# A new order of work, weights of image 0 by tap column, merged small products and shorter statistics in a normalise-and-convolve kernel

## Chip, cores and metric

The kernel runs on the eight cores of one Trainium2 chip. Each core takes 4 of the 32 images (256 channels of 48 x 48 pixels, 32-bit) and works without the others. The time is the device time of the slowest core, in microseconds (us). Engines: PE is TensorE, DVE is VectorE, ACT is ScalarE, POOL is GpSimd, SP issues all DMAs.

## What is computed

Each image is group-normalised, goes through a block whose 3 x 3 depth-mixing weights depend on the image, and is added to its input:

```python
xn  = group_norm(x)                                        # 32 groups of 8 channels
f   = relu(Wc @ xn + bc)                                   # 256 -> 64 channels
g   = relu(mean_pixels(xn) @ Wc.T + bc) * Wkk + bkk        # 3 x 3 per channel
sk  = relu(Wc @ block_max(xn, 3 x 3 blocks) + bc)          # 3 x 3 per channel
dynW[o, c] = relu(Wck[o, 0] * g[c] + Wck[o, 1] * sk[c] + bck[o])
y   = conv3x3(f, dynW) + b_ad                              # 64 -> 64 channels
out = x + Wf @ y + bf                                      # 64 -> 256 channels
```

## The kernel before

A core holds its four images n in SBUF as `X[128, n, t, 2304]`: channel pair p, half t (0 or 1). An image goes through these steps, each a helper that every engine's program calls with the image's number.

- Statistics. Of a half, either ScalarE takes mean and variance in two passes (`own_mean` L448, `own_variance` L457), or VectorE takes six strips (`strip_stats`, L659) and joins them (L663). `STRIPPED` names the images whose half 1 goes by strips. TensorE sums the halves' means over groups (`group_means` L883), ScalarE turns them (`spread_square` L468 to L473), TensorE sums variances and squares (`group_squares` L894, L896), ScalarE takes the root (`deviation` L479, L482), and VectorE scales the projection's weights in four steps (`normalise` L702 to L708, result `wcn_t`).
- Block maxima: VectorE, `outer_maxima` L675 and `middle_maxima` L681, of each half.
- Projection: TensorE makes f in three chunks c of 8 row pairs (`project`, L936, 32-bit, PSUM banks 3 to 5). Even rows stand in lanes 0 to 63, odd rows in 64 to 127. ScalarE writes f's high 16-bit part (`f_high`, L513; image 0 by chunk, L505) and the full one (`f_full`, L522); GpSimd subtracts (`f_low`, L405). SP copies the high and low parts into `even_stack` and `odd_stack` (`stack_high`, `stack_low`, L295 to L302).
- The image's weights: `project_shift` L924 and `project_features` L911 (small products), `bias` L494 and L497 on ScalarE, `pooled_features` L714, `gain_part` L721, `weight_sums` (on GpSimd L396, L399, or on VectorE L731, L734, by `SUMS_ON_POOL`), `weights_high` L686 or, on ScalarE, L528, and `weights_low` L693. Taps stand by slot: 4 slots for each of the 3 tap columns kx, 12 x 64 numbers in a lane.
- Convolution: for each chunk three `conv_first` groups of three 128 x 384 products each (L954; kind 0 high f by high weights, kind 1 by low weights, kind 2 low f by high weights), then `conv_second`, twelve 64-column products, two at a time (L966). A chunk's sum stays in one PSUM bank, is copied out to `Y` (`y_out`, L539 or L746), and goes through `unit` (L982, 32-bit) for each output half t; VectorE adds bias and input (`unit`, L757) or ScalarE and GpSimd do (`hold` L552, `add_held` L421, by `BY_ACT`), and SP stores the piece (L308, L313).

`bias_products` (L857) gives the output bias and is what GpSimd's `output_weights` (L386) waits for. `keep_warm` (L850) issues matmuls of zeros, as many as `WARM` says at four places.

The order is written out by hand: each engine's program ends in a list of calls, and each engine goes through its list strictly in order, so whatever stands behind a waiting call waits as well. Units share two pairs of banks, as `IN_F_PAIR` says, and the matmuls of one wait until the unit before in that pair is added. Semaphores count finished steps; `take` and `small_bank_read` make TensorE wait until a PSUM bank has been read.

## Time and profile before

| | |
|---|---|
| median of 3 runs | 106.62 us (106.57 to 106.88) |
| the profiled execution | 107.13 us |
| its span, slowest core (core 4) | 105.3 us |
| spans of the eight cores | 103.7 to 105.3 us |
| granted TensorE clock, mean of each core | 0.988 to 1.000 |
| TensorE busy | 93.1 us (88%) |
| VectorE busy | 79.2 us (75%) |
| ScalarE busy | 51.5 us (49%) |
| GpSimd busy | 30.4 us (29%) |
| DMA queue | 22.02 MB, 65.2% of 16 engines |

The span runs from the first to the last instruction on one core; the time of an execution is longer by what lies around it, 1.8 us here. Busy shares are averages over a start in which TensorE mostly waits or keeps warm and a long middle in which it works; where the time goes is read by stage, from the chain of waits and the windows. A matmul record is one pass; a 32-bit matmul leaves two records, a 16-bit one leaves one.

### The profile page before, as it was taken

Reading aid. Unit: us, or ns where it says so; the run is one execution under the profiler, and the core shown is the slowest. Engines: PE = TensorE matmul, PEld = TensorE weight load, DVE = VectorE, ACT = ScalarE, POOL = GpSimd, SP = SyncE. Lnnn points to the kernel's source line nnn. Section 1 sums busy time; section 2 is a strip of 40 time slices with the busy share of each in tenths; the row PEclk is TensorE's granted clock in tenths of the full one; section 3 lists DMA queues with packets and bytes.
Section 4 is the critical chain, followed back from the end, with each engine's and each line's share of the span. In section 5 each row is a group of like instructions: output and inputs, shape, how many; then the busy total and the mean of one; then the engine's idle time right before and its main releaser. Section 6 shows DMA issues by size and latency. Waiting matters only on the chain.

```text
span 105.3 us, 1795 instructions; the slowest of 8 cores (103.7 to 105.3 us)
## 1 busy us (share of the span) xinstructions
PE 93.1 (88%) x664; PEld 46.1 (44%) x664; DVE 79.2 (75%) x132; ACT 51.5 (49%) x93; POOL 30.4 (29%) x30
## 2 busy tenths in 40 slices
PE   0399999996988999999999999999999699999830
PEld 0344545483544556434265444754245343534310
DVE  0377687969995999999914999958499786645680
ACT  5004934899997987689478942400066000010100
POOL 7304970049270005406057800000007900000000
PEclk9999999999999999999999999999999999999998
DMA  3969999999259935058973551633666058773765
GB/s 53 198 210 266 316 363 322 329 339 329 114 138 185 322 74 130 21 126 217 398 300 123 131 131 71 234 149 149 269 251 208 0 125 307 296 304 149 299 239 209
DMA packets 6183, 22.12 MB, mean 210 GB/s; under 512 B 672, under 2 KB 928, under 8 KB 5280
## 3 DMA queue, kind: packets, MB, share of 16 engines
q1 hardware_dynamic: 6176, 22.02, 65.2%
q8 instruction: 5, 0.08, 0.3%
q14 instruction: 2, 0.02, 0.0%
HBM read 9.81 MB, written 9.44 MB: 183 GB/s over the span
## 4 chain that ended last, share of the span: by engine, by line
PE 56%; DMA 21%; ACT 10%; SPq 3%; issue 2%; POOL 2%; DVE 2%; DVEq 1%; ACTq 0%
PE ps L982 19%; PE ps L954 15%; DMA X<-x 15%; PE ps L966 12%; PE ps L936 8%; DMA odd_stack<-f_lo 7%; ACT unused L448 4%; POOL f_lo L405 2%; ACT unused L457 2%; DVE X L757 2%; PE ps L911 2%; ACT f_hi L505 1%; ACT f L522 1%; SPq L321 1%; SPq L322 1%
## 5 line engine op out<-in xcount | busy, mean ns | idle before, releaser
L757 DVE SCALAR_TENSOR_TENSOR X<-ps,out_bias,X 128x384 f32<-128x384 f32 x44 | 24.6, 610 | 8.8 <-PE ps L982 8.8
L982 PE MATMUL ps<-Y,const 64*128 64x384 f32 x96 | 21.3, 528 | 2.0 <-issue 0.9
L936 PE MATMUL ps<-X,wcn_t 128*64 128x384 f32 x96 | 17.9, 494 | 0.2 <-DVE wcn_t L708 0.2
L448 ACT ACTIVATE unused<-X 128x2304 bf16<-128x2304 f32 x6 | 12.7, 2118 | 9.3 <-DMA X<-x 9.2
L850 PE MATMUL ps<-f_hi 128*32 128x448 f16 x68 | 15.3, 384 | 0.0
L539 ACT ACTIVATE Y<-ps 128x384 f32<-128x384 f32 x8 | 3.8, 490 | 21.3 <-PE ps L966 21.3
L675 DVE TENSOR_REDUCE feats<-X 128x6 f32<-128x1536 f32 x8 | 13.8, 1740 | 0.4 <-DMA X<-x 0.4
L405 POOL TENSOR_TENSOR f_lo<-f,f_hi 128x1152 f16<-128x1152 f32 x4 | 10.1, 2518 | 12.2 <-ACT f L522 12.2
L457 ACT ACTIVATE unused<-X,shift 128x2304 bf16<-128x2304 f32 x6 | 13.3, 2211 | 0.0
L982 PEld LDWEIGHTS ps<-Y,const 64*128 64x128 f32 x96 | 7.7, 185 | 10.8 <-issue 10.1
L421 POOL TENSOR_TENSOR X<-X,held 128x768 f32<-128x768 f32 x2 | 3.6, 1816 | 24.2 <-ACT held L552 24.2
L936 PEld LDWEIGHTS ps<-X,wcn_t 128*64 128x64 f32 x96 | 7.3, 136 | 6.8 <-issue 5.3
L850 PEld LDWEIGHTS ps<-f_hi 128*32 128x32 f16 x68 | 6.8, 104 | 6.9 <-issue 2.0
L966 PE MATMUL ps<-even_stack,dyn_hi 128*64 128x384 f16 x36 | 8.0, 332 | 0.2 <-DMA odd_stack<-f_lo 0.2
L513 ACT ACTIVATE f_hi<-ps,f_bias 128x1152 f16<-128x1152 f32 x3 | 3.7, 1226 | 9.2 <-PE ps L936 9.2
L966 PE MATMUL ps<-odd_stack,dyn_hi 128*64 128x384 f16 x36 | 8.0, 332 | 0.0
L966 PE MATMUL ps<-even_stack,dyn_lo 128*64 128x384 f16 x36 | 7.9, 328 | 0.0
L966 PE MATMUL ps<-odd_stack,dyn_lo 128*64 128x384 f16 x36 | 7.9, 328 | 0.0
L954 PE MATMUL ps<-f_hi,dyn_hi 128*128 128x384 f16 x36 | 7.5, 330 | 0.0
L954 PE MATMUL ps<-f_hi,dyn_lo 128*128 128x384 f16 x36 | 7.3, 330 | 0.0
L954 PE MATMUL ps<-f_lo,dyn_hi 128*128 128x384 f16 x36 | 7.3, 329 | 0.0
L681 DVE TENSOR_REDUCE feats<-X 128x3 f32<-128x768 f32 x8 | 7.3, 944 | 0.0
(93 smaller groups left out, 119.4 us busy)
## 6 DMA issues: line engine op xcount, KB each, us to landing
X<-x SPq DMA_DIRECT2D x7, 1152.0 KB, 15.3
out<-X SPq DMA_DIRECT2D x9, 768.0 KB, 4.3
out<-X SPq DMA_DIRECT2D x6, 384.0 KB, 2.4
X<-x SPq DMA_DIRECT2D x2, 576.0 KB, 11.2
even_stack<-f_hi SPq DMA_DIRECT2D x4, 169.0 KB, 2.6
odd_stack<-f_hi SPq DMA_DIRECT2D x4, 169.0 KB, 2.7
even_stack<-f_lo SPq DMA_DIRECT2D x4, 169.0 KB, 2.6
odd_stack<-f_lo SPq DMA_DIRECT2D x4, 169.0 KB, 3.6
```

What stands on the lines that cost most here:

```text
L405: nc.gpsimd.tensor_tensor(f_lo[inner], f32[:, n % 2], f_hi[inner], ALU.subtract) \
L448: nc.scalar.activation(unused[:], X[:, n, t, :], ACT.Identity, scale=1.0 / PIX, accum_out=feats[:, n, t, MEAN:MEAN + 1]).then_inc(act_mean, 1)
L457: nc.scalar.activation(unused[:], X[:, n, t, :], ACT.Square, scale=1.0 / SIDE, bias=shift[:, n, t:t + 1], accum_out=feats[:, n, t, VAR:VAR ...
L539: nc.scalar.activation(Y[:, n, CPIX * c:CPIX * (c + 1)], ps[:, conv_bank(n, c), 0:CPIX], ACT.Identity).then_inc(y_ready[n][c], 1)
L675: nc.vector.tensor_reduce(found[:, 0:K:K - 1], blocks[:, 0:K:K - 1], AX.XY, ALU.max).then_inc(maxima[n], 1)
L681: nc.vector.tensor_reduce(found[:, 1], blocks[:, 1], AX.XY, ALU.max).then_inc(maxima[n], 1)
L757: ins = nc.vector.scalar_tensor_tensor(out=rows, in0=ps[:, bank + q, 0:CPIX].rearrange("p (r w) -> p r w", w=SIDE), scalar=out_bias[:, t:t ...
L850: nc.tensor.matmul(ps[0:CM // 2, 1, 0:BANK - CM], zeros, f_hi[:, LAST, 0:1, 0:CM // 2].to_broadcast([P, (BANK - CM) // (CM // 2), CM // 2] ...
L936: mm = nc.tensor.matmul(ps[CM * h:CM * (h + 1), F_BANK + c, 0:CPIX], wcn_t[:, n, t, :], rows_of(n, t, c)[:, h], start=(t == 0), stop=(t == ...
L954: nc.tensor.matmul(ps[:, conv_bank(n, c), 0:CPIX], w[:, n, kx, 0:2, :].rearrange("p s o -> p (s o)"), f[:, n, r:r + CROWS, kx:kx + SIDE], ...
L966: mm = nc.tensor.matmul(ps[rows, conv_bank(n, c), 0:CPIX], w[:, n, kx, slot, :], f[:, n, r + CROWS * c:r + CROWS * (c + 1), kx:kx + SIDE], ...
L982: nc.tensor.matmul(ps[:, bank + q, 0:CPIX], wft[lanes, t, :], Y[lanes, n, CPIX * c:CPIX * (c + 1)], start=True, stop=True).then_inc(out_mm, 1)
```

## The change

Nothing of what is computed changes. The parts:

1. Statistics with one column. `group_means` and `group_squares` sum the two halves in PSUM (two matmuls with one column in place of one with two), `spread_square` and `deviation` lose the small instruction that summed them, and the root reads PSUM. `normalise` has five steps instead of four, one of which reads PSUM.
2. Merged features. `project_both` makes the shift and the nine pooled features of images 1 to 3 in 4 matmuls of 11 columns; before, `project_shift` had 4 and `project_features` 8. `pooled_features` puts them into slots with three small instructions instead of one.
3. Image 0's weights by tap column: sums, high and low parts one column at a time, all on VectorE, and TensorE's products of high f by them one tap at a time (`conv_tap`).
4. Image 0's half 1 is loaded in three pieces instead of two.
5. A new order on every engine, with new tables. GpSimd makes the weight sums of images 1, 2 and 3 and the low weights of image 2; the two held adds go, and VectorE does these units. Image 1's half 1 goes by strips instead of image 2's. The low-part copies of image 0 are issued ahead of both loads of image 3, and those ahead of image 1's copies.

```diff
-WARM = (46, 4, 10, 8)
+WARM = (46, 3, 7, 3)
...
-        STRIPPED = (0, 2)
+        STRIPPED = (0, 1)
...
-        BY_ACT = [(0, 0, 0), (1, 2, 0)]
-        SUMS_ON_POOL = [0, 2]
-        SUMS_ON_DVE = [1, 3]
-        LOW_ON_POOL = []
+        BY_ACT = []
+        SUMS_ON_POOL = [1, 2, 3]
+        SUMS_ON_DVE = []
+        LOW_ON_POOL = [2]
...
+            stack_low(0)
             load(3, 0)
-            stack_low(0)
+            load(3, 1)
             stack_high(1)
             stack_low(1)
-            load(3, 1)
...
-                var, std, r0, e, scale = (norm[:, n, q:q + 1] for q in range(5))
+                r0, e, half, scale, std = (norm[:, n, q:q + 1] for q in range(5))
...
-                nc.vector.tensor_scalar(e, var, r0, r0, ALU.mult, ALU.mult).then_inc(norm_step, 1)
-                dve.wait_ge(norm_step, at + 2)
-                nc.vector.tensor_scalar(scale, e, -0.5, 1.5, ALU.mult, ALU.add).then_inc(norm_step, 1)
+                nc.vector.tensor_scalar(e, group_variance(n), EPS, r0, ALU.add, ALU.mult).then_inc(norm_step, 1)
+                nc.vector.tensor_scalar(half, r0, -0.5, None, ALU.mult).then_inc(norm_step, 1)
                 dve.wait_ge(norm_step, at + 3)
+                nc.vector.tensor_scalar(scale, e, half, 1.5, ALU.mult, ALU.add).then_inc(norm_step, 1)
...
+            def weight_sums_of_column(kx):
+
+                dve.wait_ge(relu_ready, POOLED_STEPS)
+                dve.wait_ge(gain_sum, 1)
...
+                nc.vector.tensor_tensor(b, w1, s, ALU.mult).then_inc(part_step, 1)
+                dve.wait_ge(part_step, kx + 1)
+                nc.vector.tensor_tensor(a, a, b, ALU.add).then_inc(part_sum, 1)
...
+            def project_both(n):
+
+                pe.wait_ge(maxima[n], 4)
+                pe.wait_ge(neg_ready, n + 1)
+                mm = project_columns(n, slice(0, MEAN + 1))
+                mm.then_inc(shift_mm, 1)
+                small_read[0] = (relu_ready, POOLED_STEPS * (n + 1))
...
+            def conv_tap(c, kind, kx):
...
+                pe.wait_ge((dyn_hi_ready, dyn_lo_ready)[kind][0], kx + 1)
...
                 if kind == 2:
                     pe.wait_ge(f_lo_ready[n], 1)
+                    pe.wait_ge(dyn_hi_ready[n], K if n == 0 else 1)
```

What the new order does to the instructions is shown at three places. In the changed kernel lines have new numbers: L404 and L407 are the weight sums on GpSimd, L413 `f_low`, L420 low weights, L761 and L763 the sum of a column, L768 and L774 its high and low part, L706 to L713 `normalise`, L1025 `conv_tap`, L1012 `conv_first`, L1037 `conv_second`, L993 `project`, L962 the small products.

GpSimd, from the output weights to its end, before:

```order
L386 TENSOR_SCALAR const<-const,bnd 128x256
L396 TENSOR_TENSOR dyn_b<-const,pooled 128x768
L399 TENSOR_TENSOR dyn_a<-dyn_a,dyn_b 128x768
L405 TENSOR_TENSOR f_lo<-f,f_hi 128x24x48 x2
L421 TENSOR_TENSOR X<-X,held 128x768
L396 TENSOR_TENSOR dyn_b<-const,pooled 128x768
L399 TENSOR_TENSOR dyn_a<-dyn_a,dyn_b 128x768
L405 TENSOR_TENSOR f_lo<-f,f_hi 128x24x48
L421 TENSOR_TENSOR X<-X,held 128x768
L405 TENSOR_TENSOR f_lo<-f,f_hi 128x24x48
```

and in the change:

```order
L394 TENSOR_SCALAR const<-const,bnd 128x256
L413 TENSOR_TENSOR f_lo<-f,f_hi 128x24x48 x2
L404 TENSOR_TENSOR dyn_b<-const,pooled 128x768
L407 TENSOR_TENSOR dyn_a<-dyn_a,dyn_b 128x768
L404 TENSOR_TENSOR dyn_b<-const,pooled 128x768
L407 TENSOR_TENSOR dyn_a<-dyn_a,dyn_b 128x768
L413 TENSOR_TENSOR f_lo<-f,f_hi 128x24x48
L420 TENSOR_TENSOR dyn_lo<-dyn_b,dyn_hi 128x768
L413 TENSOR_TENSOR f_lo<-f,f_hi 128x24x48
L404 TENSOR_TENSOR dyn_b<-const,pooled 128x768
L407 TENSOR_TENSOR dyn_a<-dyn_a,dyn_b 128x768
```

The sums of image 0, ahead of all f_lo before, are gone from GpSimd, the held adds too; the sums of image 1 stand behind its f_lo, image 2's next to them, and image 3's at the end.

VectorE, from image 0's high weights to image 1's normalisation, before:

```order
L686 TENSOR_SCALAR dyn_hi<-dyn_a 128x768
L681 TENSOR_REDUCE feats<-X 128x3
L693 SCALAR_TENSOR_TENSOR dyn_lo<-dyn_a,dyn_hi 128x768
L681 TENSOR_REDUCE feats<-X 128x3 x2
L659 BN_STATS strips<-X 128x6
L702 RECIPROCAL norm<-norm 128x1
L704 TENSOR_SCALAR norm<-norm 128x1
L706 TENSOR_SCALAR norm<-norm 128x1
L708 TENSOR_SCALAR wcn_t<-const,norm 128x128
```

and in the change, from the second group of strips on:

```order
L662 BN_STATS strips<-X 128x6
L768 TENSOR_SCALAR dyn_hi<-dyn_a 128x256 x2
L774 SCALAR_TENSOR_TENSOR dyn_lo<-dyn_a,dyn_hi 128x256
L662 BN_STATS strips<-X 128x6 x4
L666 BN_AGGR feats<-strips 128x2
L774 SCALAR_TENSOR_TENSOR dyn_lo<-dyn_a,dyn_hi 128x256
L761 TENSOR_TENSOR dyn_b<-const,pooled 128x256
L763 TENSOR_TENSOR dyn_a<-dyn_a,dyn_b 128x256
L768 TENSOR_SCALAR dyn_hi<-dyn_a 128x256
L774 SCALAR_TENSOR_TENSOR dyn_lo<-dyn_a,dyn_hi 128x256
L706 RECIPROCAL norm<-norm 128x1
L708 TENSOR_SCALAR norm<-ps,norm 128x1
```

Image 0's weights are spread over three columns with four strips and the join of image 1 between, and the whole of column 2 stands ahead of image 1's normalisation.

TensorE, from image 0's last projection to image 1's, before:

```order
L936 MATMUL ps<-X,wcn_t 64x384 x8
L883 MATMUL ps<-feats,const 64x2 x2
L850 MATMUL ps<-f_hi 32x448 x8
L954 MATMUL ps<-f_hi,dyn_hi 128x384 x9
L954 MATMUL ps<-f_hi,dyn_lo 128x384 x9
L894 MATMUL ps<-feats,const 64x2
L896 MATMUL ps<-spread,const 64x2
L894 MATMUL ps<-feats,const 64x2
L896 MATMUL ps<-spread,const 64x2
L954 MATMUL ps<-f_lo,dyn_hi 128x384 x9
```

and in the change:

```order
L993 MATMUL ps<-X,wcn_t 64x384 x4
L901 MATMUL ps<-f_hi 32x448 x3
L1025 MATMUL ps<-f_hi,dyn_hi 128x384 x4
L1025 MATMUL ps<-f_hi,dyn_lo 128x384 x3
L1025 MATMUL ps<-f_hi,dyn_hi 128x384 x2
L908 MATMUL ps<-const 128x1 x2
L935 MATMUL ps<-feats,const 64x1 x4
L1025 MATMUL ps<-f_hi,dyn_lo 128x384 x2
L947 MATMUL ps<-feats,const 64x1 x2
L950 MATMUL ps<-spread,const 64x1 x2
L947 MATMUL ps<-feats,const 64x1 x2
L950 MATMUL ps<-spread,const 64x1 x2
```

The bias products (L908) stood ahead of the features of image 0 (L857, two rows above the first shown) and now stand behind nine taps; the means of image 1 (L935) follow them.

## Rows read from the trace of the kernel before

**Rows 1.** the chain that ended last, in order of time: start, us, what

```profile
32.30 6.88 DMA odd_stack<-f_lo
...
82.15 0.88 issue
```

**Rows 2.** windows of core 4: stretch, busy us (count) by engine, clock, DMA

```profile
42.60:98.10 55.50, 54.21 (x393) 25.40 (x391) 43.24 (x66) 21.84 (x39) 12.87 (x7) 1.00 0.55 189
98.10:105.30 7.20, 2.59 (x14) 0.91 (x12) 3.41 (x7) 0.49 (x1) 0.00 (x0) 0.95 0.68 268
```

**Rows 3.** the same chain, TensorE's pieces: start, us, line, matmul records

```profile
40.61 2.10 PE ps L966 x24
...
50.74 1.44 PE ps L936 x8
...
52.79 0.82 PE ps L911 x16
53.61 0.60 PE ps L954 x3
...
61.33 1.59 PE ps L954 x9
62.92 0.22 PE ps L894 x4
63.14 0.12 PE ps L896 x4
...
66.38 0.23 PE ps L924 x8
...
68.92 1.49 PE ps L982 x8
...
71.27 0.92 PE ps L982 x4
...
92.62 0.85 PE ps L982 x4
```

**Rows 4.** the timeline of VectorE: start, us, instruction

```profile
18.88 0.35 DVE L708 TENSOR_SCALAR wcn_t<-const,norm 128x128 f32<-128x128 f32 x1
...
27.10 0.56 DVE L686 TENSOR_SCALAR dyn_hi<-dyn_a 128x768 f16<-128x768 f32 x1
...
40.35 0.96 DVE L734 TENSOR_TENSOR dyn_a<-dyn_a,dyn_b 128x768 f32<-128x768 f32 x1
41.34 2.47 DVE L686 TENSOR_SCALAR dyn_hi<-dyn_a 128x768 f16<-128x768 f32 x1
...
58.81 2.33 DVE L693 SCALAR_TENSOR_TENSOR dyn_lo<-dyn_a,dyn_hi 128x768 f16<-128x768 f32 x1
```

**Rows 5.** the timeline of GpSimd

```profile
21.83 0.56 POOL L386 TENSOR_SCALAR const<-const,bnd 128x256 f32<-128x256 f32 x1 [6.55 <-PE ps L857]
...
40.72 2.68 POOL L405 TENSOR_TENSOR f_lo<-f,f_hi 128x1152 f16<-128x1152 f32 x1 [8.95 <-ACT f L522]
...
53.95 1.49 POOL L396 TENSOR_TENSOR dyn_b<-const,pooled 128x768 f32<-128x768 f32 x1 [3.88 <-DVE pooled L714]
55.53 1.82 POOL L399 TENSOR_TENSOR dyn_a<-dyn_a,dyn_b 128x768 f32<-128x768 f32 x1
58.10 2.23 POOL L405 TENSOR_TENSOR f_lo<-f,f_hi 128x1152 f16<-128x1152 f32 x1 [0.75 <-ACT f L522]
```

**Rows 6.** groups by line and form: out<-in xcount, busy us, mean ns, idle before

```profile
L675 DVE TENSOR_REDUCE feats<-X 128x6 f32<-128x1536 f32 x8 | 13.8, 1740 | 0.4 <-DMA X<-x 0.4
L457 ACT ACTIVATE unused<-X,shift 128x2304 bf16<-128x2304 f32 x6 | 13.3, 2211 | 0.0
...
L681 DVE TENSOR_REDUCE feats<-X 128x3 f32<-128x768 f32 x8 | 7.3, 944 | 0.0
...
L659 DVE BATCH_NORM_STATS2 strips<-X 128x6 f32<-128x384 f32 x12 | 5.9, 548 | 1.4 <-DMA X<-x 1.4
...
L513 ACT ACTIVATE f_hi<-ps,f_bias 128x1152 f16<-128x1152 f32 x3 | 3.7, 1226 | 9.2 <-PE ps L936 9.2
```

More of the change, by code:

```diff
@@ L146, in build @@
         eps = sb("eps", [P, 1])
-        shares = sb("shares", [P, 2 * HALVES])
         ones = sb("ones", [P, P])
@@ L177, in build @@
         loaded = [[sem(f"loaded_{n}_{t}") for t in range(HALVES)] for n in range(N)]
-        first_rows = sem("first_rows")
+        pieces = [sem(f"piece_{k}") for k in range(PIECES - 1)] + [loaded[0][1]]
         stacked = [sem(f"stacked_{n}") for n in range(N)]
@@ L317, in _ @@
             load(0, 0)
-            for s, sem_in in enumerate((first_rows, loaded[0][1])):
-                rows = slice(PIX // 2 * s, PIX // 2 * (s + 1))
+            for s, sem_in in enumerate(pieces):
+                rows = slice(PIX // PIECES * s, PIX // PIECES * (s + 1))
                 sp.dma_start(X[:, 0, 1, rows], xd[0, :, 1, rows]).then_inc(sem_in, 16)
@@ L803, in _ @@
+            normalise(3)
+            unit(0, 0, 1)
+            unit(0, 0, 0)
+            outer_maxima(3, 1)
             unit(1, 0, 1)
+            gain_part(3)
+            pooled_features(3)
             unit(1, 0, 0)
-            normalise(3)
-            unit(0, 1, 0)
-            outer_maxima(3, 1)
-            unit(0, 1, 1)
+            unit(2, 2, 0)
+            unit(1, 2, 1)
+            unit(1, 2, 0)
+            unit(2, 2, 1)
+            unit(1, 1, 1)
+            y_out(2, 1)
+            unit(1, 1, 0)
@@ L898, in group_squares, with project_columns @@
+                    for t in range(HALVES):
+                        mm = nc.tensor.matmul(group_variance(n)[lanes], gsum[lanes, :], spread[lanes, n, t:t + 1],
+                                              start=False, stop=(t == HALVES - 1))
                 mm.then_inc(squares_mm, 1)
-                small_read[0] = (var_ready, n + 1)
-            def project_features(n):
+                small_read[0] = (wcn_ready, n + 1)
+            def project_columns(n, columns):
                 pe.wait_ge(wcn_ready, n + 1)
-                pe.wait_ge(maxima[n], 4)
@@ L905, in project_features @@
                 small_bank_read()
-                for h, rows in ((0, EVEN_ROWS), (1, ODD_ROWS)):
-                    for at, taken in ((0, slice(rows[0], rows[1] + 1)), (2, slice(0, K, K - 1))):
-                        for t in range(HALVES):
-                            moving = feats[:, n, t, 0:TAPS].rearrange("p (g l) -> p g l", l=K)[:, taken]
-                            mm = nc.tensor.matmul(projected(n)[CM * h:CM * (h + 1), K * at:K * (at + 2)],
-                                                  wcn_t[:, n, t, :], moving,
-                                                  start=(t == 0), stop=(t == HALVES - 1))
@@ L957, in conv_first @@
                                      start=(kind == 0 and kx == 0), stop=False)
+            def conv_tap(c, kind, kx):
+                if kind == 0:
+                    pe.wait_ge(f_hi_ready, CHUNKS - c)
+                    if kx == 0:
+                        take(conv_bank(0, c), (y_ready[0][c], 1))
+                pe.wait_ge((dyn_hi_ready, dyn_lo_ready)[kind][0], kx + 1)
+                r = 1 + CROWS * c
+                nc.tensor.matmul(ps[:, conv_bank(0, c), 0:CPIX],
+                                 (dyn_hi, dyn_lo)[kind][:, 0, kx, 0:2, :].rearrange("p s o -> p (s o)"),
+                                 f_hi[:, 0, r:r + CROWS, kx:kx + SIDE],
+                                 start=(kind == 0 and kx == 0), stop=False)
             def conv_second(n, c):
@@ L1019, in _ @@
-            group_squares(2)
+            group_means(2)
+            conv_second(0, 0)
+            group_squares(2)
+            unit(0, 2, 1)
+            unit(0, 1, 1)
+            project_both(2)
+            project(2, 2)
+            project(2, 1)
+            project(2, 0)
+            unit(0, 1, 0)
+            conv_first(1, 0, 0)
+            conv_first(1, 0, 2)
+            conv_first(1, 0, 1)
+            group_means(3)
+            conv_second(1, 0)
+            unit(0, 2, 0)
+            group_squares(3)
@@ new lines, in _ @@
+            conv_first(1, 2, 0)
+            conv_first(2, 2, 0)
+            conv_first(1, 2, 1)
+            conv_first(1, 2, 2)
+            unit(0, 0, 1)
+            unit(0, 0, 0)
+            conv_second(1, 2)
+            project(3, 2)
+            project(3, 1)
+            project(3, 0)
+            unit(1, 0, 1)
+            project_both(3)
+            conv_first(2, 2, 2)
+            conv_first(2, 2, 1)
+            conv_first(2, 1, 0)
+            conv_second(2, 2)
+            unit(1, 0, 0)
```

398 lines of the change are left out of this document (202 added, 196 removed).

## Prediction

> **What bounds the kernel now.** I read the table of cores first: 103.7 to 105.3 us, a granted clock of 0.988 or more everywhere, so all cores do the same and one of them may stand for all. The chain that ended last comes next, since it says what the end hangs on in each stretch. It has three stages. To 42.7 us it goes by loads, statistics and image 0's chain, and near its end by a low-part copy that took 6.88 us to land, up to 39.2 [rows 1]. From 42.7 to 98.1 it is TensorE almost alone; the windows show 54.2 us busy of 55.5, so about 1.3 us idle, 0.88 of them in one wait after image 2's last second-tap products [rows 1, 2]. From 98.1 to the end, 7.2 us, run the last three output units, their adds and the last store [rows 2]. So a gain has to come from TensorE's own work, from its few waits, or from an earlier start of the second stage.
>
> The other engines matter where TensorE waits for them. The timelines of VectorE and GpSimd show one thing that the busy shares hide: they hold each other up. VectorE's high weights of image 1 took 2.47 us at 41.34, though the same operation took 0.56 at 27.10, and ended with GpSimd's f_lo at 43.4; its low weights of image 2 took 2.33 us at 58.81 behind the f_lo that began at 58.10. An add of two SBUF operands (0.96 us at 40.35), begun first, was not stretched, and the f_lo behind it was, to 2.68 from 2.23 [rows 4, 5]. Whoever begins first holds the other for the whole instruction.
>
> **Image 0's chain: +0.7 us.** The single-column statistics put two more matmuls into the product of means and four into that of squares, some 0.1 and 0.25 us by the 0.22 + 0.12 us of today's four matmuls of squares [rows 3]. Against that one small ScalarE instruction per image goes, with its accumulator read, and VectorE gets one small step more. I let these cancel; between all of the added and none of the removed (+0.5) and the reverse (-0.3) nothing else changes sign. So the scaled weights, ready at 19.2 (18.88 + 0.35) [rows 4], stay about there. Cutting image 0's second half into three loads can make its strips a little earlier, but the means stand behind 46 warm-up matmuls that are not fewer: 0.
>
> From there VectorE does outer maxima (1.74), middle maxima (0.94) [rows 6], the gain part, three small ReLUs and the columns. A product or sum on a third of the weights is put at 0.42 us (a third of the 0.96 for all of them [rows 4] and a fixed part), a high column at 0.3. A strip is 0.49 from start to start (0.548 of its own [rows 6], overlapped). Columns 0 and 1 then have their high weights at about 26.1 and 26.4, against 27.7 for all of image 0 now, and TensorE does nine taps and the bias products by 28.3. GpSimd's output weights wait for those: 28.4 to 29.0 (0.56 [rows 5]), then its f_lo. VectorE by then has done the strips of image 1, which ScalarE did before, and stands at low column 1, a two-operand instruction; it goes first at 29.0, f_lo runs 29.4 to 31.6, and **column 2's product, next on VectorE, waits those 2.2 us**. High column 2 comes at 32.8, low at 33.2, and only then image 1's normalisation, queued behind: scaled weights at 34.45 against 33.8 now. Queued behind it on TensorE are projections (1.44 alone, about 4.1 for three in a row [rows 3]), the merged product (0.35), six taps (1.1), and the three second-tap groups (1.05 each by [rows 3]) with a small product between: 43.4, against 42.7. The late copy is gone: the low parts of image 0 are issued ahead of image 3's loads and land near 35, four microseconds before they are wanted. But it only hid work that now ends later for another reason.
>
> **TensorE's own work from there: -2.5 us.** Count the stretches of 16-bit products between 32-bit ones, from the first output unit to the last second tap: 20 now, 12 in the new order. A stretch of three costs 0.60, where three inside nine cost 0.53 or less (1.59), and after it a unit costs 0.85, where one behind a 32-bit product costs 0.745 (1.49 for two) [rows 3]. With the marginal 0.50 of a longer stretch a turn is 0.2 us: 8 x 0.2 = 1.6. The projections, units and taps are otherwise the same in number. The merged product: today features 0.82 + shift 0.23 to 0.34, for images 2 and 3 some 2.2 us; then two of 0.35 (eight records, as the shift has now): -1.5. The statistics' additional matmuls give back 2 x 0.25 and 0.12: +0.6 [rows 3]. So -0.9.
>
> **Waits in that stage: -1.6, +2.1 us.** Today's 1.3 us idle goes, as the units that made it (0.92 instead of 0.85 after a wait, four or five times, 0.3 us [rows 3]) stand elsewhere. New ones, walked by the same rows:
> Image 1's low features wait on ScalarE: shift product 38.9, bias and gain 0.6, high 1.2 and full 1.2 [rows 6], 41.8. VectorE's gain part of image 1 begins at 41.6 and holds f_lo back to 42.6, so it ends at 44.85, with the sums of image 1 behind it. Normalisation of image 2 begins at 44.3. Its last step, on 128x128 in SBUF, meets the sums' product (1.49 [rows 5]) and ends at 46.7 instead of 45.6; projection 2 waits for it: +1.1. The low weights of image 1 wait behind gain part 2, itself behind GpSimd's next product: +0.4. ScalarE's four passes over image 3 (2.2 each [rows 6], and 0.2 for each read) end at 54.5, and image 3's mean is wanted at 53.9: +0.6. Beyond 55 us I find none: sums of image 2 (55.2), f_lo 2 (60.3), low weights 2 (65), f_lo 3 (72.6), sums 3 (76) are each there 2 us or more before TensorE asks, image 3's low weights at 86.9 against 87.1. The held adds of GpSimd (3.6 us) and VectorE's sums of images 1 and 3 go; four more halves of units (0.61 each) come to VectorE, in places where it waits for TensorE today.
>
> **The end: 0.** A unit finished before the last second tap, then three, in alternating banks, as now: 7.2 us.
>
> **Sum.** +0.7 - 1.6 - 0.9 - 1.6 + 2.1 = -1.3 us. The profiled execution took 107.13 us (span 105.3, 1.8 around it), so 105.8; it stands 0.5 above the median 106.62, so the median becomes **105.3 us**. What a measurement of this kernel can tell from no change is 0.3%, 106.3 to 106.9. The unknown prices: a column's sum or product, bounded by 0.32 (a third of the whole one) and 0.96 (the whole one), of which three stand on the path (column 2's two and low column 2): -0.3 to +1.6; taken near the third. The merged product, bounded by 0.23 and 0.82, twice: -0.2, +0.9.
>
> **Rivals.**
> *The small steps collide too (slower).* The rows have no one-column VectorE step under a GpSimd operation: all four normalisations of today fall where GpSimd is idle. If a 128x1 step on SBUF is held as the 128x768 ones were, normalisation 2 alternates with GpSimd: half at 44.9, the sums' product to 46.5, scale at 46.5, the sums' add (1.82 [rows 5]) to 48.6, scaled weights at 48.9 in place of 46.7. TensorE has nothing else queued: +2.2, **107.5 us**. It decides if the sums' product starts before the scale step. For it: the two start within half a microsecond of each other in my walk. Against: nothing shows that so small a step is held. The Trainium skill ("SBUF — State Buffer", Who interferes with whom) says that an instruction with two SBUF inputs, and a tensor_scalar in a two-port mode, take the pair of ports that GpSimd uses, exclusively; "VectorE: DVE Perf Modes" (Mode 2×_2P) lets a single-source instruction with equal outermost sizes into that mode. The trace agrees for the large ones; for one column no run here shows it.
> *f_lo 1 before gain part 1 (no change).* I have them 0.2 us apart. The other way round the gain part ends at 45.0, the outer maxima behind it at 46.7, normalisation 2 at 48.0: +1.3, **106.6 us**.
> *No collision in image 0's chain (faster).* If f_lo 0 begins after column 2's product, scaled weights 1 come at 32.7: -1.8, **103.5 us**. It needs GpSimd's output weights 0.8 us later, or VectorE 0.8 us earlier.
> *The clock falls (slower).* Only 3 warm-ups remain before the taps instead of 8, and I see some 5 us idle between 24.8 and 34.5. The granted clock was 1.00 in each window of the busy part, and 0.95 in the last 7.2 us, where TensorE was busy 2.6 [rows 2]. At 1.2 GHz for projection 1 the 4 us become about 6: **107.3 us**.
>
> **Chances.** Forecast 0.46 (its own range 104.3 to 106.2), small steps 0.20, f_lo first 0.13, no collision 0.14, clock 0.07. Faster 0.60, same 0.13, slower 0.27. Range 103.3 to 107.5: it reaches to the fast rival and to the slowest one's time, and leaves out what lies beyond either, some 2 in 10.
>
> **What would show it.** Right: a product of column 2 (L761) near 2.6 us, ending with f_lo 0; high column 0 at 26; scaled weights 1 at 34 to 35 (L713); image 0's last second tap near 43.4; 12 stretches of 16-bit products after it, TensorE idle about 2 us, most before projection 2; last second tap near 96.8, then 7.2 us. Wrong: one-column steps of 0.5 us or more (L709, L711), TensorE waiting over 2 us before projection 2 or for low weights of image 3, a granted clock below 0.95 before 90 us, or a tail longer than 7.5.

## Result and profile after

The change makes the kernel slower: 117.72 us (median of four runs, 117.35 to 117.86) against 106.68 us (106.57 to 106.88), a ratio of 1.102, 95% interval 1.099 to 1.106. The forecast was 105.3 us, range 103.3 to 107.5: wrong in sign and by 12 us. The profiled execution took 117.62 us, its slowest core 115.8.

The table of cores is again the first thing to read. Columns: span, mean granted clock.

```profile
core 0: 115.7 us, clock 0.832
core 1: 115.1 us, clock 0.841
core 2: 115.6 us, clock 0.834
core 3: 115.8 us, clock 0.833
core 4: 114.3 us, clock 0.838
...
core 7: 115.7 us, clock 0.833
```

No core of the kernel before was below 0.988. The windows of core 3 say when the clock went (stretch, its length, busy us and count of PE, PEld, DVE, ACT, POOL, granted clock, DMA share, GB/s):

```profile
20.00:22.00 2.00, 2.00 (x20) 1.18 (x20) 2.00 (x2) 1.94 (x6) 0.00 (x0) 1.00 1.05 346
22.00:24.00 2.00, 2.00 (x22) 1.13 (x18) 1.94 (x6) 2.00 (x4) 0.00 (x0) 1.00 0.90 332
24.00:26.00 2.00, 1.29 (x7) 0.22 (x3) 1.93 (x6) 1.94 (x4) 0.00 (x0) 0.81 0.76 266
34.00:36.00 2.00, 2.00 (x9) 0.67 (x8) 2.00 (x3) 1.91 (x2) 0.00 (x0) 0.50 1.06 231
36.00:38.00 2.00, 2.00 (x10) 0.78 (x8) 2.00 (x3) 1.94 (x4) 0.00 (x0) 0.60 1.00 300
46.70:107.90 61.20, 60.58 (x381) 28.56 (x379) 40.15 (x73) 19.17 (x29) 16.55 (x9) 0.81 0.44 152
107.90:115.80 7.90, 2.90 (x13) 1.03 (x12) 3.45 (x7) 0.49 (x1) 0.00 (x0) 0.68 0.63 246
```

There are two falls. One, to 0.81, comes at 24 us and lasts to the tail; it lies between the two levels of 1.2 and 2.4 GHz. The other, to 0.50 (1.2 GHz), takes some three microseconds at 34 to 37, after a stretch in which TensorE had little to do. The stages add up to the loss: image 0's last second tap ends at 46.7 (42.7 before), from there to the last second tap it takes 61.2 us (55.4, [rows 2]), and the tail 7.9 (7.2): +4.0 + 5.8 + 0.7 = 10.5 us of span. TensorE is busy 60.6 of those 61.2 us, so the loss of the middle is no wait. One unit's matmul shows roughly what 0.81 costs: L1053, the unit, took 603 ns a record; the same unit took 528 before. The forecast's 53.4 us (96.8 less 43.4) times 603/528 are 61.0. The factor is an estimate only: in the chain of waits two units in a row took 1.80 us (at 64.25) against 1.49 [rows 3], 1.21 times. The same order of work at full clock took 52.8 us for this stretch in a later run (core 0 of e12), so the clock cost some 8 of the 61.2 us.

What TensorE did before the fall, from its timeline of core 3 (start, us, instruction):

```profile
19.85 0.41 PE L962 MATMUL ps<-feats,wcn_t 128*64 128x2 f32 x8 [0.23 <-DVE wcn_t L713]
20.07 2.82 PE L993 MATMUL ps<-X,wcn_t 128*64 128x384 f32 x16
22.68 0.41 PE L962 MATMUL ps<-feats,wcn_t 128*64 128x9 f32 x8
22.89 1.61 PE L993 MATMUL ps<-X,wcn_t 128*64 128x384 f32 x8
24.43 0.86 PE L901 MATMUL ps<-f_hi 128*32 128x448 f16 x3
26.71 0.95 PE L1025 MATMUL ps<-f_hi,dyn_hi 128*128 128x384 f16 x4 [1.42 <-DVE dyn_hi L768]
...
35.23 5.76 PE L993 MATMUL ps<-X,wcn_t 128*64 128x384 f32 x24
```

Image 0's three projections stand in a row with only the 0.41 us of features in it, because the bias products (0.6 us) have moved behind them. The last of them ends at 24.5; the clock has been down since about 24.0. Projection 1 at 35.23 took 5.76 us for its 24 records, partly at 0.50.

VectorE and GpSimd went as forecast, as their timelines show:

```profile
30.56 2.20 DVE L768 TENSOR_SCALAR dyn_hi<-dyn_a 128x256 f16<-128x256 f32 x1
...
33.89 0.35 DVE L713 TENSOR_SCALAR wcn_t<-const,norm 128x128 f32<-128x128 f32 x1
...
48.17 0.22 DVE L708 TENSOR_SCALAR norm<-ps,norm 128x1 f32<-128x1 f32 x1
48.31 0.15 DVE L709 TENSOR_SCALAR norm<-norm 128x1 f32<-128x1 f32 x1
48.49 0.21 DVE L711 TENSOR_SCALAR norm<-norm 128x1 f32<-128x1 f32 x1
48.74 1.07 DVE L713 TENSOR_SCALAR wcn_t<-const,norm 128x128 f32<-128x128 f32 x1
```

```profile
30.23 2.38 POOL L413 TENSOR_TENSOR f_lo<-f,f_hi 128x1152 f16<-128x1152 f32 x1
...
47.91 1.81 POOL L407 TENSOR_TENSOR dyn_a<-dyn_a,dyn_b 128x768 f32<-128x768 f32 x1
```

A column 2 operation is held by f_lo 0 (here its high part, which the forecast had as its product), scaled weights 1 begin at 33.9, and scaled weights 2 (L713) take 1.07 us under the sums' add. The one-column steps L708 to L711 run under the same add in 0.15 to 0.22 us, close to the 0.15 to 0.27 us of the kernel before: the slower rival, which wanted them held, is refuted.

### The profile page after: what moved, and what is told of

The parts are those of the page before. It is cut to its first block, busy times and chain, and to the rows that moved or that the text cites. A ratio compares the mean times of both kernels' runs of the same rounds, so it can differ in the third digit from the quotient of the medians.

```text
span 115.8 us, 1787 instructions; the slowest of 8 cores (114.3 to 115.8 us)
## 1 busy us (share of the span) xinstructions
PE 103.1 (89%) x647; PEld 49.9 (43%) x647; DVE 80.0 (69%) x154; ACT 48.4 (42%) x73; POOL 31.2 (27%) x31
## 4 chain that ended last, share of the span: by engine, by line
PE 77%; DVE 14%; issue 2%; DMA 2%; DVEq 0%; ACT 0%; ACTq 0%
PE ps L1053 17%; PE ps L1012 16%; PE ps L1037 13%; PE ps L993 13%; PE ps L901 10%; DVE strips L662 2%; DMA const<-consts 2%; DVE dyn_hi L768 2%; DVE X L799 2%; DVE feats L679 2%; PE ps L1025 1%; PE ps L947 1%; PE ps L950 1%; DVE wcn_t L713 1%; DVE dyn_b L761 1%
## 5 line engine op out<-in xcount | busy, mean ns | idle before, releaser
L799 DVE SCALAR_TENSOR_TENSOR X<-ps,out_bias,X 128x384 f32<-128x384 f32 x48 | 26.6, 610 | 14.3 <-PE ps L1053 14.2
L1053 PE MATMUL ps<-Y,const 64*128 64x384 f32 x96 | 23.4, 603 | 0.7 <-DVE X L799 0.7
L993 PE MATMUL ps<-X,wcn_t 128*64 128x384 f32 x96 | 20.1, 570 | 0.0
L413 POOL TENSOR_TENSOR f_lo<-f,f_hi 128x1152 f16<-128x1152 f32 x4 | 9.1, 2266 | 20.7 <-ACT f L527 20.7
L1053 PEld LDWEIGHTS ps<-Y,const 64*128 64x128 f32 x96 | 8.9, 213 | 10.8 <-issue 10.8
L993 PEld LDWEIGHTS ps<-X,wcn_t 128*64 128x64 f32 x96 | 8.2, 158 | 9.0 <-issue 7.8
L1012 PE MATMUL ps<-f_lo,dyn_hi 128*128 128x384 f16 x36 | 8.7, 372 | 1.0 <-DVE dyn_hi L768 1.0
L1037 PE MATMUL ps<-odd_stack,dyn_hi 128*64 128x384 f16 x36 | 9.4, 375 | 0.0
L1037 PE MATMUL ps<-even_stack,dyn_hi 128*64 128x384 f16 x36 | 9.4, 375 | 0.0
L1037 PE MATMUL ps<-even_stack,dyn_lo 128*64 128x384 f16 x36 | 9.2, 370 | 0.0
L1037 PE MATMUL ps<-odd_stack,dyn_lo 128*64 128x384 f16 x36 | 9.2, 370 | 0.0
L788 DVE COPY Y<-ps 128x384 f32<-128x384 f32 x5 | 2.8, 555 | 6.5 <-PE ps L1037 6.5
L1012 PE MATMUL ps<-f_hi,dyn_lo 128*128 128x384 f16 x27 | 6.7, 370 | 0.0
L1012 PE MATMUL ps<-f_hi,dyn_hi 128*128 128x384 f16 x27 | 6.5, 370 | 0.0
L407 POOL TENSOR_TENSOR dyn_a<-dyn_a,dyn_b 128x768 f32<-128x768 f32 x3 | 6.0, 2006 | 1.1 <-DVE dyn_a L734 1.0
```

The lines of the kernel that those rows point to most:

```text
L407: nc.gpsimd.tensor_tensor(a, a, b, ALU.add).then_inc(dyn_sum[n], 1)
L413: nc.gpsimd.tensor_tensor(f_lo[inner], f32[:, n % 2], f_hi[inner], ALU.subtract) \
L799: ins = nc.vector.scalar_tensor_tensor(out=rows, in0=ps[:, bank + q, 0:CPIX].rearrange("p (r w) -> p r w", w=SIDE), scalar=out_bias[:, t:t ...
L993: mm = nc.tensor.matmul(ps[CM * h:CM * (h + 1), F_BANK + c, 0:CPIX], wcn_t[:, n, t, :], rows_of(n, t, c)[:, h], start=(t == 0), stop=(t == ...
L1012: nc.tensor.matmul(ps[:, conv_bank(n, c), 0:CPIX], w[:, n, kx, 0:2, :].rearrange("p s o -> p (s o)"), f[:, n, r:r + CROWS, kx:kx + SIDE], ...
L1037: mm = nc.tensor.matmul(ps[rows, conv_bank(n, c), 0:CPIX], w[:, n, kx, slot, :], f[:, n, r + CROWS * c:r + CROWS * (c + 1), kx:kx + SIDE], ...
```

## Experiments

Theory A: the row of projections brings the fall to 0.81. Rivals: fewer warm-up matmuls bring it (theory B), or something else of the new order does (theory D), such as the idle stretch behind the row. Theory F is about the other fall: idle stretches bring the dip to 0.50. The five groups of runs (e1 to e4, e5 to e8, e9 to e12, e13 to e16, e17 and e18) ran on four chips, the first and the last on the same, each beside runs of the kernel before; on the chip of the second group that kernel itself took 115.7 to 116.6 us in six of seven runs, with two, four or six cores near 0.85, so there only kernels of the group are compared, and by their clocks. Every fall below is dated by windows of half a microsecond.

### e1, the bias products back in the row

```diff
 project(0, 2)
+bias_products()
 project(0, 1)
```
(and taken out behind the taps)

> The changed kernel with the bias products moved back between image 0's first and second projection (0.6 us of small matmuls there, none behind the taps). In the changed kernel the granted clock of every core falls from 1.00 to 0.81 between 22.7 and 24.3 us, some 4 us after image 0's projections begin, and stays there to 108 us. Theory A, the projections in an unbroken row bring the fall: the clock stays at 1.00 through the long middle as before, and the time is 104 to 107 us. Theory B, the fewer warm-ups ahead of them do, or D, something else of the new order (what VectorE, ScalarE and the DMAs do at the same time): still 0.81 and 116 to 118 us. Beside the clock GpSimd's output weights come at 21.5 instead of 29.4, so its f_lo 0 comes earlier too.

110.99 us (110.61 to 112.11), above the 104 to 107 of theory A. No 0.81 on any core. But GpSimd's output weights and f_lo 0 follow the bias products; on core 0 f_lo 0 began at 25.9, held VectorE's high columns 0 and 1 (L768, 2.51 us for both), and TensorE idled 3.65 us; the dip to 0.50 began between 28 and 31 us and on three cores lasted to 40 or 41. Moving the bias products had a reason, then; what they also did in the old place was to part the projections.

### e2, warm-ups as before

`WARM = (46, 4, 10, 3)` in place of `(46, 3, 7, 3)`.

> The changed kernel with 4 and 10 warm-up matmuls of zeros ahead of image 0's projections, as before the change, instead of 3 and 7; the 0.2 us in which TensorE idles ahead of the first projection is filled. Theory B, the warm-ups matter: clock 1.00 after 25 us, 104 to 107 us. Theories A and D: the clock falls to 0.81 near 24 us all the same, 117 to 118 us.

118.92 us, clock 0.824 to 0.842, 0.81 from 24 us. The warm-ups ahead of the row are not the cause.

### e3, the kernel before with the row

```diff
 project(0, 2)
-bias_products()
 project_features(0)
 project(0, 1)
 project(0, 0)
+bias_products()
```
(`project_features(0)` now stands behind `project(0, 1)`)

> The kernel before with only its bias products moved, from between the first and second projection of image 0 to behind the third, so that the three projections follow one another with only the features' small matmuls between. Theory A: its clock falls to 0.81 near 24 us too, and it takes 114 to 118 us. Theories B and D: the clock stays at 1.00, and it takes 106.5 to 107.5 us, within 1 us of the kernel before.

122.09 us (121.06 and 123.11), against 107.22 for the kernel before and 114 to 118 expected. Two calls moved, not one: the features (0.7 to 0.8 us) now stand between the second and third projection. In the profiled run die 0 fell at 23 to 24 us, and die 1 did not:

```profile
core 0: 119.2 us, clock 0.835
core 1: 117.2 us, clock 0.850
...
core 4: 107.1 us, clock 0.999
...
core 6: 106.9 us, clock 1.000
```

The program is the same on all, so the row is worth 0 or 12 us from core to core. The cores that kept their clock took some 2 us more than in the kernel before (106.8 to 107.1 against 103.9 to 105.4), so that part of the loss is not the fall. In the other run cores 2, 3, 6 and 7 stood at 0.83: neighbouring cores (0/1, 2/3, 4/5, 6/7) fall together. So the row can bring the fall without anything else of the change; whether the late bias products or the row do it in this kernel is settled by e8.

### e4, zeros between the projections; e13, half as many

```diff
 project(0, 2)
+keep_warm(4)
 project(0, 1)
```

> The changed kernel with four warm-up matmuls of zeros (0.8 us) between image 0's first and second projection, the bias products where the change has them. Theory A in the form that any break of the row does: clock 1.00, 105 to 107 us. Theory A in the form that only idle or small products help, B and D: 0.81 and 117 to 119 us.

109.22 us, no 0.81 anywhere, clocks 0.952 to 0.981. The time missed the 105 to 107 of theory A: the dip to 0.50 is left. e11 is the same kernel on another chip:

> e4 once more, the same kernel, on the chip of this group, timed. If the break inside image 0's row is what keeps the clock up: no 0.81 before 40 us, 108.5 to 110 us. Rival (the first chip was lenient; on another one the dip's rest doesn't save it): 0.81 after image 0's or image 1's projections, 114 to 118.

110.47 us (ratio 1.031, interval 1.026 to 1.035), a little above expected, and no 0.81 in its profile either. e13 has two zeros instead of four:

> The change with two zero matmuls (0.37 to 0.4 us) instead of four between image 0's second and third projection, and nothing else. Four of them kept all eight cores at 1.00 at 24 us in both groups. If the size of the pause matters and 0.4 us is too little (the small products of the features, 0.41 us in the same row, did not help): 0.81 from 23 to 25 us on some or all pairs of cores, 115 to 119. If any pause between the first two projections will do: as e4, 109 to 111.

(The edit stands between the first and the second projection, as in e4; the text above calls them second and third.) 108.55 us, 24 us passed at 1.00 on every core: some 0.4 us of zeros between the first two projections do what 0.41 us of small products between the last two did not. Place and kind of work differ at once here, so which of the two counts is not shown. That the break itself keeps the clock at 24 us is well supported: in the twelve profiled runs of the change with zeros there (e4, e5, e7 and e10 to e18), no core of 96 fell at 24 us; in the three without any break (the change, e2 and e6) all 24 did. But in e13 cores 0 and 1 now fell to 0.81 at 53 us and cores 0 to 3 at 67.5, each time for about four microseconds, where images 2 and 3 have their rows.

### e5 and e6, the idle stretches filled

e5 is e4 with 6, 4 and 7 more zero matmuls ahead of image 0's taps by column, of image 1's means and of image 0's products of low f; e6 has such a fill (9, 3 and 6 more) and no pause in the row.

> The change with a few zero matmuls between image 0's second and third projection (as in e4) and, added here, more zero matmuls in the idle stretches between 24.8 and 34 us (ahead of image 0's high columns, ahead of image 1's means and ahead of image 0's first taps), so that TensorE has no stretch of over a microsecond without work before projection 1. Theory A (the unbroken row of three projections brings the clock of 0.81) together with theory F (the idle stretch alone brings the dip to 0.50 at 32 to 39 us): granted clock 1.00 from 8 to 100 us on all cores, projection 1 about 4.1 us instead of 5.4, span some 1.3 to 2.5 us shorter than e4, time 106.0 to 108.0 against 109.2. If the working of the prediction is right at full clock, the time is then 105.3 to 106.5. Rival (the dip has nothing to do with idleness): dip stays at 0.50, time 109 to 110.

> The change with zero matmuls in the idle stretches between 24.8 and 34 us only, and none inside the row of three projections. Theory A: the granted clock falls to 0.81 at 23 to 25 us as in the change and stays there; the dip to 0.50 is gone; time 114.5 to 117. Rival (the idle stretch after the row is what brings 0.81): clock 1.00, time 105 to 108.

e6: 118.0 us, 1 us above expected, 0.81 from 23 to 25 on, so the idle stretch behind the row is not its cause. The dip stayed on cores 0, 1, 5 and 6 and was gone on the other four, so theory F was right for half of them. e5: 117.39 us, wrong for my theory as it stood. The dip was gone and 24 us was passed at 1.00, but all cores fell between 39.1 and 40.5 us. The windows of its core 3:

```profile
36.00:38.00 2.00, 2.00 (x14) 1.00 0.51 143
38.00:40.00 2.00, 2.00 (x20) 0.98 0.94 249
40.00:42.00 2.00, 2.00 (x17) 0.81 1.08 286
42.00:100.00 58.00, 56.99 (x373) 0.81 0.47 163
```

and its timeline:

```profile
35.74 4.09 PE L1002 MATMUL ps<-X,wcn_t 128*64 128x384 f32 x24
```

That is image 1's row of three. In e4 (on another chip) the dip lay over it and it did no harm; e11 and e12 below repeat the pair on one chip. Two hazards of opposite sign: an idle stretch costs a dip, and a row that comes at full clock can cost the rest of the run.

### e7, column 2 ahead of the strips; e8, e3 with zeros in the row

e7 is e5 with VectorE's column 2 of image 0 ahead of image 1's four strips. Its fill is also placed otherwise: 10 and 2 zeros where e5 has 4 and 7.

> e5 with VectorE's column 2 of image 0 (sum and high part) put ahead of the four strips of image 1's input, so that its high part doesn't run beside f_lo 0. Expected if the held column 2 (2.2 us) is on the path: the first taps end 0.5 to 1.5 us earlier than in e5, time 0.3 to 1.5 us below e5. Rival: the strips (0.55 to 0.6 us each) come later by as much and the means and projection 1 with them, time as e5 or up to 1 us above.

> e3 (the kernel before with its bias products behind the third projection, 122 us) with four zero matmuls between its first and second projection. Theory A: clock 1.00 on all cores, time 106.5 to 108. Rival (it is the late place of the bias products, not the row): clock 0.81 on at least one die, time 115 to 122.

e7 took 118.06 us and fell at 40 us as e5 did, so only what lies ahead of that can be compared. The hold is gone: column 2's product took 0.42 us at 28.00 on core 0, where e5's took 2.44, and f_lo 0 ran 2.23 us alone. Yet scaled weights 1 began 15.4 us after image 0's first projection (15.1 in e5), as the strips came later by as much. So the 2.2 us are real but moving column 2 gains nothing. e8 took 113.91 us in its one run, above the 106.5 to 108 expected, with no 0.81, on the chip where the kernel before mostly lost 9 us. So the late bias products alone do not bring the fall. Part of its time is a long dip to 0.50 at 30 to 37, since TensorE had nothing to do there:

```profile
28.00:30.00 2.00, 0.45 (x3) 1.00 0.53 134
30.00:32.00 2.00, 0.00 (x0) 0.71 0.43 99
32.00:34.00 2.00, 0.63 (x3) 0.50 0.91 286
```

### e9 to e12, another chip

> The kernel before, unchanged, for its profile on the chip of this group of runs: on the chip of the last group most of its runs lost 9 us on two or four cores. If the cause is the same as in the change, those cores show a granted clock of 0.81 from within a few microseconds of a stretch of three projections (24 or 41 us) to the end, time 115 to 117; on a chip like the first, 1.00 and 107.

> e5 (zeros in image 0's row of projections and in the idle stretches) with four zero matmuls between the first and the second projection of images 1, 2 and 3 too. e5 fell to 0.81 at 39.6 to 40.8 us, 4 to 5 us after projection 1 began. Theory A2 (any unbroken row of three projections that follows a full stretch of work can bring 0.81, and a pause of 0.6 us inside it prevents it): clock 1.00 to the end, time 105.5 to 108.5, and below e5 in this group wherever e5 falls. Rival (it is the sum of the work over some longer stretch, not the row; the filled stretch from 8 to 40 us is what tips it): 0.81 from 39 to 45 us as in e5, time 116 to 119.

> e5 once more, the same kernel, beside e10 and e11 on one chip. If the fill is what brought 0.81 at 40 us: it falls here again, 116 to 118. If the chip did: on a lenient chip it stays at 1.00, 106 to 108.

e9, the kernel before: 106.88 us in the profiled run, 1.00 throughout; the other run 115.98, with cores 4 and 5 at 0.85 and 6 and 7 at 0.93. So the kernel before isn't immune, and a chip differs from the next. e10, with a pause in each image's row, showed no 0.81 in its profile, nor a mean clock below 0.965 in four runs, and took 112.35 us (ratio 1.050, interval 1.046 to 1.053), above the 105.5 to 108.5 expected: its five cores without a dip spanned 106.1 to 108.2, against 104.0 to 105.3 for those of e12, so three more pauses cost some 2.5 us, and core 3 had two dips. e12, the same kernel as e5, took 117.18 us; in each of its three runs one pair of cores had a mean clock below 0.87. In the profiled one (116.72) only cores 4 and 5 fell (39.5 us). Cores 6 and 7 had the 0.50 dip and did not fall; cores 0 to 3 had neither:

```profile
core 0: 104.0 us, clock 0.999
...
core 2: 105.3 us, clock 0.988
...
core 4: 114.6 us, clock 0.869
core 5: 114.9 us, clock 0.869
```

Core 0 is the change's own order of work at full clock. Beside e12, e10 differs only in its pauses in images 1 to 3, and none of its cores in four runs was below 0.965; that is the evidence for image 1's row. It holds for long falls only, as one of four microseconds lowers a mean clock by less than 0.01.

### e14 to e16, how much of a pause

e14 is e5 with image 1's small products behind its first projection, e15 is e10 with pauses in images 0 and 1 only, e16 is e15 with two zeros where it has four.

> e5 with image 1's small products (L971, 0.43 us) moved from behind its three projections to between the first and the second: a pause that costs nothing. If 0.4 us of small products are enough of a pause ahead of the later projections: clock 1.00 at 40 us on all cores, 105.5 to 107.5. If not, as e5: 0.81 from 39 to 41 us on some or all pairs, 115 to 118.

> e10 with the four zeros inside image 1's projections kept and those in images 2 and 3 left out. e10 never showed 0.81, but its third and fourth image paid 0.7 us each and core 3 had a second dip at 50 to 55. If a pause in the first two images is enough: clock 1.00 but for the dip at 31 to 35 us on a few cores, slowest core 105.5 to 108, time 107 to 109. If a later row can bring 0.81 too (images 2 and 3): 0.81 from 50 or 65 us.

> e15 with two zeros where it has four, and two more ahead of image 0's last projection: pauses of 0.4 us. If short pauses in several places do as well as a long one: no 0.81, slowest core 105.0 to 107, 106.5 to 108.5. If each has to be 0.7 us: 0.81 from 24 or 40 us, 114 to 118.

Medians of 111.2, 110.55 and 109.88 us, all slower than the 106.7 of the kernel before and above what was expected. In all three profiled runs all cores passed 40 us at 1.00 where e5 had fallen on every core of one chip and two of another. e14's pause was not free, against what I expected: the small products waited 1.56 us for VectorE's features, so it shows a pause of 2 us. All three fell later, in pairs, at images 2 and 3, some for 4 us and some until 83 to 85; in one run each of e14 and e15 all of die 0 stood near 0.9. Core 4 of e14, windows and timeline:

```profile
66.00:69.00 3.00, 3.00 (x20) 0.99 0.96 317
69.00:72.00 3.00, 3.00 (x25) 0.81 0.03 5
72.00:81.00 9.00, 9.00 (x52) 0.81 0.38 126
...
84.00:87.00 3.00, 3.00 (x23) 1.00 1.00 335
```

```profile
64.29 4.04 PE L1002 MATMUL ps<-X,wcn_t 128*64 128x384 f32 x24
```

### e17 and e18, the rows broken by work that is there anyway

By now each fall that I dated began 3 to 6.5 us after the start of a row of 24 records (16 and 8 with the features between, in image 0). The kernel before has no 24 without a stop: image 1 goes 16, a small product, 8, and images 2 and 3 one chunk at a time, with units, taps and small products between (records of 8 at 48.39, 50.67, 54.14 and at 67.41, 72.71, 75.00 in its timeline). In image 0 its first 8 and the other 16 are parted by the bias products and the features. The change had put all four images in a row, which I had read as a gain.

One row of the kernel before doesn't fit so simple a count. Its image 1 (timeline of core 4) has the very shape that fell in image 0 of the change, and held 1.00:

```profile
33.89 2.80 PE L936 MATMUL ps<-X,wcn_t 128*64 128x384 f32 x16 [0.18 <-DVE wcn_t L708]
36.52 0.40 PE L924 MATMUL ps<-feats,wcn_t 128*64 128x2 f32 x8
36.73 1.54 PE L936 MATMUL ps<-X,wcn_t 128*64 128x384 f32 x8
```

So the number of records doesn't decide alone; what else does isn't shown. e17 parts each row of the change:

```diff
 project(0, 2)
+keep_warm(2)
 project(0, 1)
...
 project(1, 1)
+project_both(1)
 project(1, 0)
-project_both(1)
...
 project(2, 2)
+unit(0, 1, 0)
 project(2, 1)
 project(2, 0)
-unit(0, 1, 0)
...
-conv_second(1, 2)
 project(3, 2)
+conv_second(1, 2)
 project(3, 1)
```

e17 has the fill of e5 as well, e18 has not.

> In the kernel before no more than two chunks' projections stand in a row (16 records), in the change three do (24 records) for all four images; every fall to 0.81 so far began within 3.5 to 6 us of the start of a row of 24. Here each row is broken, for images 1 to 3 by work that has to be done anyway (the small products, one output unit, one chunk's second taps) and for image 0 by two zero matmuls; the idle stretches are filled as in e5. If the unbroken row is the cause: no 0.81 on any core in most runs, slowest core 104.5 to 106.5 (0.50 dips at 31 to 35 us on single cores at most), time 106 to 108. If it is the density of the whole and real work is no pause: 0.81 from 40, 53 or 68 us on some pairs, 109 to 117.

> e17 without the zeros in the idle stretches. If the unbroken row is the cause: no 0.81; the dip to 0.50 at 32 to 38 us is back on all cores, slowest core 105.5 to 107.5, time 107.5 to 109.5. If real work is no pause: 0.81 from 53 or 68 us on some pairs, as in e13.

e17: 107.66 us against 106.85, ratio 1.009 (1.005 to 1.013). No core's mean clock was below 0.983 in seven runs:

```profile
core 0: 104.7 us, clock 0.997
core 1: 104.9 us, clock 1.000
core 2: 105.5 us, clock 0.985
core 3: 105.1 us, clock 0.998
core 4: 104.7 us, clock 1.000
...
core 7: 105.5 us, clock 0.999
```

e18: 109.46 us, ratio 1.024 (1.021 to 1.027), no 0.81 in its profiled run and every core's mean at 0.963 or more in six runs; the dip to 0.50 at 32 to 38 is back on all cores. So with its rows broken and its idle stretches filled the change loses 0.8 us instead of 11.0, and the fill is worth 1.8 of the difference. On this very chip e2 and e3 had fallen, so the break in image 0 was needed. That those in images 1 to 3 were is not shown: e5, with its fill and unbroken rows, did not run on this chip, and e4, which did, held 1.00 through its unbroken rows of images 2 and 3. No version beats the kernel before.

## Why the prediction was wrong

**The step that failed is the clock.** It stood as a rival of its own, "The clock falls (slower)", with a chance of 0.07 and a price of 2 us for projection 1 at 1.2 GHz. That dip did come (5.76 us instead of 4.1). What failed is the reading that idleness was the only danger. I had taken the granted clock of 1.00 in each busy window [rows 2] as a property of the load, and asked only where TensorE would have less to do. I counted the projections' grouping as a saving in turns and never listed the rows of before and of the change beside each other: at most 16 records without a stop against 24. In its place the runs showed a clock of 0.81 from 24 us to the tail, on top of the dip, which together made the time 11.0 us longer than before. That the row in image 0 brings it is shown by e3 with e8 (the row costs the kernel before 12 us on some cores, and zeros inside it take the fall away) and by e1, e4, e11 and e13 (light work behind the first projection keeps the change at 1.00). For image 1's row the evidence is e10 beside e12; for those of images 2 and 3 it is only that the falls of e13 to e16 lie there. The fall is only likely in a row, not certain: the same row fell or not from core to core and chip to chip (e3, e12). What makes a row dangerous beyond its length stays open. The kernel before fell too at times, and where in its run is not shown, since no profile of it has caught a fall. An estimate can be made from the mean clocks: its fallen cores on the chip of e5 to e8 had 0.847 to 0.856, close to the cores of e6 that fell at 24 us and had no dip (0.843 to 0.851), while the cores of e5 and e7, which fell near 40, had 0.869 to 0.877 in their profiles. So it probably fell in image 0 as well, with its row parted, and a parted row makes the fall rarer and doesn't exclude it.

The Trainium skill ("TensorE: Matmul & The Clock Gate", Part 1) describes a peak-current limiter that takes a whole die to 13/16 of the clock once three of its cores run dense matmuls, holds it while the load lasts, and is not tripped by zero operands. The value agrees (0.81), and so does what zeros did in e4. Two things differ here: pairs of cores fell, not dies (e12, e16), and in e13 to e16 the clock came back after 4 to 15 us with TensorE as busy as before. By that page a kernel of sustained dense matmuls on all cores is to be planned at 13/16, while the kernel before, busy for 54.2 of 55.5 us, ran at 1.00; which of the two a run got hung here on how image 0's row is parted and on the chip.

**Image 0's chain, +0.7: right in mechanism, too low in size.** Scaled weights 1 were forecast at 34.45 and came at 33.9 in the change and at 34.65 in e17. The held column 2 took 2.2 to 2.4 us (e17's chain of waits on core 7):

```profile
30.37 2.38 DVE dyn_b L761
...
34.65 0.35 DVE wcn_t L713
```

To compare one core with another I count from image 0's first projection. To image 0's last second tap it is 23.0 us in the kernel before (19.7 to 42.7, core 4), was forecast at 23.7, and is 24.8 in e12 (19.05 to 43.8, core 0) and 24.9 in e17 (19.95 to 44.8, core 7): +1.8 and +1.9, of which 0.9 and 0.4 are the zeros between the projections.

**TensorE's own work and its waits, -2.5, -1.6 and +2.1: close in sum.** Together -2.0 from image 0's last second tap to the last one. At full clock it took 52.8 us in e12 (43.8 to 96.6) and 53.0 in e17 (44.8 to 97.8), against 55.4: -2.6 and -2.4. In e12 TensorE was idle 0.8 us between 43.8 and 96.0, where I had walked some 2: scaled weights 2 kept projection 2 waiting 0.56 us there (1.1 forecast), the low weights of image 1 cost 0.24 (0.4 forecast), and nothing waited for image 3's mean (0.6 forecast). So the waits shrank by 0.5 us and the work by 2.1, where the forecast had the waits grow by 0.5 and the work shrink by 2.5. The 0.4 us of work that is missing can be found in the count of stretches: between units and projections there are 12 stretches of 16-bit products in the change and in e12, as counted, but 18 in the kernel before and not 20, and two turns less at 0.2 us are 0.4. The rival "f_lo 1 before gain part 1" is refuted: at full clock gain part 1 went first (1.02 us at 41.79) and f_lo 1 was stretched behind it (2.83 us from 42.07, to 44.9), as forecast. In the change itself the slow clock kept the two apart (42.61 and 44.16).

**The end, 0.** 7.4 us in e12, 7.7 in e17, 7.9 in the change, whose tail ran at 0.68.

**The sum at full clock** is then +1.8 - 2.6 + 0.2 = -0.6 for e12 and +1.9 - 2.4 + 0.5 = 0.0 for e17, from the same point of the run; the forecast's was -1.3. The spans say the same: cores 0 to 3 of e12 averaged 104.4 us, the eight of e9 104.2. In the time of the slowest core e17 loses 0.8 us. The changed kernel itself gives one more look: in one of its four runs cores 2 and 3 had mean clocks of 0.968 and 0.980 and spanned 106.0 and 103.3 us, where its other cores took 114.9 to 116.0. So the clock is the loss; with single cores differing by 1 to 2 us, a gain of 1.3 us at full clock can be neither confirmed nor excluded by them. Even at full clock these versions gained little or nothing, and part of the expected gain is the price of keeping the clock up: zeros, fill, and a unit that waits 0.60 us inside image 2's row of e17. Whether another way to part the rows leaves a gain is open; it wasn't tried.

## What to carry to other kernels

Where an order of work is changed on all cores, list for each engine's densest instructions how many stand in a row without a stop, before and after. Removing stops is not free: here parting image 0's projections by half a microsecond of light work gave back 9 us (117.72 to 108.55, on different chips). Where the clock of the kernel before is 1.00 everywhere, that may be an edge it stands on and not a margin; and when a change loses evenly over all stages with TensorE busy throughout, look at the granted clock before any wait. An idle stretch and a row too dense are opposite hazards, and filling the first made the second reach further (e12 beside e11).

## What the runs showed of the hardware

- Granted clock 0.81 for 84 us on all cores after a row of 16 and 8 projections' records (128 x 384, 32-bit) with 0.41 us of small products between. Neighbouring cores fell together, others of the same die did not always. In the change it lasted to the tail; in e13 to e16 it ended after 4 to 15 us.
- With zero matmuls (0.4 or 0.9 us of them) between the first two projections none of 96 cores fell at 24 us (twelve profiled runs of the change, on four chips); without any break 24 of 24 did (three profiled runs).
- A dip to 0.50 of 3 to 10 us followed idle stretches of TensorE: at 34 us in the change, between 28 and 41 in e1. Filling them took it away on all cores in the profiled run of e17 and left it on four of e6's eight.
- One-column VectorE steps are not held by a GpSimd operation (0.15 to 0.22 us), while a 128x128 one is (1.07 us for 0.35) and a 128x256 one is (2.2 to 2.4 us for 0.3 to 0.42).
- The kernel before, unchanged, ran at 107 us on three chips (but for one run at 116) and mostly at 116 on a fourth, where two, four or six of its cores had a mean clock near 0.85.
